# Where VectorE computes the shift of the last layer norm: before or after the next block's statistics

## The chip, the cores and the metric

The kernel runs on one core of one Trainium2 chip. The metric is the device time of one execution, in microseconds (us). A profiled execution has a time of its own; its span runs from its first to its last instruction. An instruction's engine is PE (TensorE), ACT (ScalarE), DVE (VectorE), POOL (GpSimd) or SP (SyncE, which issues DMAs only).

## The reference, cut to what matters

The program is one transformer block for 16 sequences of 512 tokens with 128 features: a latent attention with a decay, a causal attention, and a mixture of eight experts of which each token takes two. What the change touches is the very last step. In the terms of the kernel, for each token:

```
s   = h + y0 + y1                       # residual and the rows of the token's two experts
out = (s - mean(s)) / sqrt(var(s) + 1e-5) + x1
```

## The kernel before, in words

Two attention programs and the experts' program run one after the other. The experts' program (`experts_program`, from line 968) has a preparation stage (normalise, route and scatter the rows), 39 tiles of expert products, and a last stage, which sums, normalises and stores. The change is in the last stage, in the program of VectorE.

The last stage works through 16 blocks (one sequence each, 512 tokens as 128 partitions x 4 x 128 numbers; BATCH is 16, QT is 4). No tool schedules it: each engine has its own loop, and semaphores tie the loops together. For block n:

- SP, lines 1140 to 1152: loads y0 (L1142) and y1 (L1143) into one of three pairs of buffers. From n = 3 on it then waits for `out_ready` of block n-3 and stores that block (L1146, the last three in L1149); only behind this store come the loads of block n+1. Each of the three transfers is 256 KB.
- DVE, `sum_up(n)`: first add (L1491, h + y0) and second add (L1495, + y1). Then `shift(n-1)` (L1501), which makes -mean x rstd of the block before, 128x4 numbers. Then the statistics (L1510, four `bn_stats`) and the aggregation (L1515, four `bn_aggr`) of block n.
- POOL: variance plus epsilon (L1576, "small", 128x4), the power -0.5 (L1580, "pow", 128x4), then `close(n-1)` (L1571), which adds x1 to the normalised block before, 128x512.
- ACT: four activations (L1289) that normalise block n with shift and rstd.

So block n goes DVE adds, statistics, aggregation, POOL small, POOL pow, DVE shift, ACT norm, POOL close, SP store. The small tensors (moments, small, shift, rstd, statistics) have two buffers each, the sum `acc` has four.

The waits of DVE in this stage: a first add for its y0 and for the store of block n-4; a second add for its y1; `shift(n)` for `out_rstd` (pow of block n) and for ACT to have normalised block n-2; the aggregation of block n, in the kernel before, for `shift(n-2)`, which reads the moments that are overwritten. POOL's pow of block n waits for ACT to have normalised block n-2; `close(n)` waits for ACT to have normalised block n.

Of the kernel before, what the change touches and what calls it, by code (L numbers as in the profile page):

```python
# [70 lines left out]
def wait(eng, sem, value):  # L71

    if isinstance(value, int) and value <= 0:
        return
    eng.wait_ge(sem, value)
# [892 lines left out]
def experts_program(nc, t):  # L968
# [4 lines left out]
    with ctx:  # L973
# [6 lines left out]
        def sem(name):  # L980
            return ctx.enter_context(nc.semaphore(name))
# [109 lines left out]
        out_rstd, out_shift, out_normed = sem("out_rstd"), sem("out_shift"), sem("out_normed")  # L1091
# [202 lines left out]
        def _(dve):  # L1294
# [193 lines left out]
            def sum_up(n):  # L1488
                dve.wait_ge(y0_loaded[n % 3], 16 * (n // 3 + 1))
                wait(dve, out_stored[n % 4], 16 * (n // 4))  # L1490
                nc.vector.tensor_tensor(acc[n % 4][:, :, :], h_all[:, n, :, :], y0[n % 3][:, :, :], ALU.add)\  # L1491
                  .then_inc(first_added, 1)
                dve.wait_ge(first_added, n + 1)
                dve.wait_ge(y1_loaded[n % 3], 16 * (n // 3 + 1))
                nc.vector.tensor_tensor(acc[n % 4][:, :, :], acc[n % 4][:, :, :], y1[n % 3][:, :, :], ALU.add)\  # L1495
                  .then_inc(second_added, 1)

            def shift(n):
                dve.wait_ge(out_rstd, n + 1)
                wait(dve, out_normed, n - 1)  # L1500
                nc.vector.scalar_tensor_tensor(out=shift2[n % 2][:, :], in0=mom2[n % 2][:, :, 0], scalar=-1.0,  # L1501
                                               in1=rstd2[n % 2][:, :], op0=ALU.mult, op1=ALU.mult).then_inc(out_shift, 1)

            for n in range(BATCH):
                sum_up(n)
                if n > 0:
                    shift(n - 1)
                dve.wait_ge(second_added, n + 1)
                for c in range(QT):
                    last = nc.vector.bn_stats(bn2[n % 2][:, c, :], acc[n % 4][:, c, :])  # L1510
                last.then_inc(out_stats, 1)
                dve.wait_ge(out_stats, n + 1)
                wait(dve, out_shift, n - 1)
                for c in range(QT):
                    last = nc.vector.bn_aggr(mom2[n % 2][:, c, :], bn2[n % 2][:, c, :])  # L1515
                last.then_inc(out_moments, 1)
            shift(BATCH - 1)

        @block.gpsimd
# [406 lines left out]
```

## Time and profile before

| what | value |
|---|---|
| median of 3 runs | 2786.31 us (2782.33 to 2788.38) |
| profiled execution, its own time | 2767.14 us |
| its span | 2765.4 us |
| busy, share of the span | PE 74%, DVE 66%, ACT 56%, POOL 45% |
| last stage | about 2679 us to the end of the span |

The profiled execution is 19.17 us shorter than the median of the runs and 1.7 us longer than its span. The shares of busy time are those of the whole program. PE does nothing in the last stage. A row of the timeline gives start, length, engine, line, operation, tensors (output<-input), shape and count; in brackets stands how long the engine sat idle before it and who ended that. "SPq" is a DMA being issued. A start slightly before the end of the row above is an overlap of two instructions on one engine.

### The profile page before, as it was taken

The numbers are of one execution on the slowest core, as the hardware profiler recorded it, in microseconds if no ns is written. First come the engines' busy times: TensorE is split into PE (matmuls) and PEld (weight loads), VectorE is DVE, ScalarE is ACT, GpSimd is POOL, SyncE is SP. The second block draws the span as 40 slices with busy tenths as digits, with TensorE's granted clock in tenths as the row PEclk, the third lists the DMA queues.
The fourth block names the chain that finished last, engine by engine and source line by source line (L and its number), as shares of the span: only waits on it lengthen the run. The fifth ranks groups of instructions, "written<-read, shape, count | busy, mean of one in ns | idle before, by whom it ended". The sixth has DMA issues, their size and how long they took to land. (4 is left out here: it accounts for less than half of the span.)

```text
span 2765.4 us, 60471 instructions
## 1 busy us (share of the span) xinstructions
PE 2046.2 (74%) x15467; PEld 879.2 (32%) x15467; DVE 1815.1 (66%) x6236; ACT 1539.5 (56%) x2969; POOL 1234.3 (45%) x2050
## 2 busy tenths in 40 slices
PE   2888888888888888898889888888861111599960
PEld 1233222222222222322222222222221111488850
DVE  3788878787878777676667667666623332466656
ACT  1687777777777777765556556555631111244423
POOL 1354545454545454443334333333314555455556
PEclk9999999999999999998999989998975555799985
DMA  4334444443444444243233423342214000332224
GB/s 117 97 106 111 110 103 113 107 122 99 115 106 106 107 105 105 69 93 75 66 75 87 83 63 70 83 96 63 63 28 168 29 28 30 105 114 89 76 72 141
DMA packets 246413, 248.53 MB, mean 90 GB/s; under 512 B 21750, under 2 KB 216136, under 8 KB 245896
## 3 DMA queue, kind: packets, MB, share of 16 engines
q1 hardware_dynamic: 236968, 225.80, 32.2%
q0 software_dynamic: 9088, 18.89, 2.1%
q8 instruction: 111, 1.82, 0.3%
q14 instruction: 246, 2.02, 0.2%
HBM read 130.95 MB, written 115.20 MB: 89 GB/s over the span
## 5 line engine op out<-in xcount | busy, mean ns | idle before, releaser
L615 ACT ACTIVATE probs<-score_b 128x640 f32<-128x640 f32 (+4 forms) x2048 | 1117.4, 569 | 617.3 <-PE score_b L470 337.6
L742 DVE CUSTOM_DVE_ANT_0 junk<-score_a,decay 128x512 bf16<-128x512 f32 x1024 | 683.1, 686 | 225.9 <-PE score_a L447 213.5
L447 PE MATMUL score_a<-near 48*128 48x512 bf16 x1552 | 602.5, 401 | 228.9 <-DVE maxima L742 156.1
L488 PE MATMUL heads_sum<-probs,values 128*9 128x256 f32 (+3 forms) x6144 | 538.1, 454 | 0.1
L470 PE MATMUL score_b<-near 51*128 51x512 bf16 x1024 | 378.2, 409 | 44.7 <-ACT probs L615 37.6
L447 PEld LDWEIGHTS score_a<-near 48*128 48x128 bf16 x1552 | 144.7, 94 | 768.9 <-DVE maxima L742 532.2
L742 DVE CUSTOM_DVE_ANT_0 junk<-score_a,causal 128x128 bf16<-128x128 f32 (+3 forms) x528 | 252.0, 487 | 171.2 <-PE score_a L447 144.5
L868 POOL TENSOR_SCALAR_AFFINE_SELECT probs<-probs 128x512 f32<-128x512 f32 x256 | 163.5, 639 | 414.6 <-ACT probs L615 414.2
L861 POOL TENSOR_SCALAR_AFFINE_SELECT probs<-probs 128x512 f32<-128x512 f32 x256 | 176.1, 688 | 366.8 <-ACT probs L615 366.7
L464 PE MATMUL score_b<-near 51*128 51x128 bf16 (+3 forms) x1024 | 305.4, 307 | 1.7 <-ACT probs L615 0.4
L466 PE MATMUL score_b<-far 51*128 51x512 bf16 (+3 forms) x1024 | 294.5, 302 | 0.0
L742 DVE CUSTOM_DVE_ANT_0 junk<-score_b,causal 128x128 bf16<-128x128 f32 x496 | 235.3, 487 | 87.5 <-PE score_b L447 84.7
L1562 POOL DMA_INDIRECT returned_rows<-y_out,rows x156 | 152.9, 980 | 148.8 <-DVE y_out L1466 111.4
L1547 POOL DMA_INDIRECT gathered_rows<-picked,target x128 | 129.0, 1008 | 134.0 <-issue 133.2
L488 PEld LDWEIGHTS heads_sum<-probs,values 128*9 128x9 f32 x6144 | 118.2, 90 | 221.0 <-issue 204.9
L1165 PE MATMUL turn_ps<-eye,picked 128*128 128x128 f32 x64 | 17.8, 434 | 228.3 <-DVE picked L1329 228.3
L742 DVE DVE_READ_ACCUMULATOR2_ANT maxima<- 128x1 f32 x2048 | 168.6, 82 | 0.0
L447 PE MATMUL score_b<-near 48*128 48x512 bf16 x496 | 164.3, 402 | 1.6 <-DVE maxima L742 1.1
L863 POOL TENSOR_SCALAR_AFFINE_SELECT probs<-probs 128x512 f32<-128x512 f32 x256 | 163.4, 638 | 0.0
L1282 ACT ACTIVATE gated<-gate_ps 128x512 f32<-128x512 f32 x117 | 69.7, 595 | 156.7 <-PE gate_ps L1206 155.3
L470 PEld LDWEIGHTS score_b<-near 51*128 51x128 bf16 x1024 | 81.6, 94 | 183.3 <-ACT probs L615 157.1
L934 POOL TENSOR_TENSOR parts<-scaled,parts 128x512 bf16<-128x512 f32 x96 | 111.1, 1157 | 51.2 <-ACT parts L646 51.1
(200 smaller groups left out, 3098.9 us busy)
## 6 DMA issues: line engine op xcount, KB each, us to landing
near<-split_terms SPq DMA_DIRECT2D x128, 384.0 KB, 7.9
split_terms<-parts SPq DMA_DIRECT2D x96, 384.0 KB, 3.1
split_terms<-parts SPq DMA_DIRECT2D x96, 256.0 KB, 3.1
far<-split_terms SPq DMA_DIRECT2D x256, 96.0 KB, 2.5
split_terms<-parts SPq DMA_DIRECT2D x96, 128.0 KB, 3.3
rows<-gathered_rows SPq DMA_DIRECT2D x39, 264.0 KB, 2.7
x_in<-in_x SPq DMA_DIRECT2D x32, 256.0 KB, 3.2
rows<-returned_rows SPq DMA_DIRECT2D x32, 256.0 KB, 3.4
```

Of the source, the lines that this page charges most:

```text
L447: nc.tensor.matmul(ps[:, 0:keys], head_rows(par, Q_UP, h, TERM_ROWS)[:, P * qt:P * (qt + 1)], head_rows(par, K_DOWN, h, TERM_ROWS)[:, 0:ke ...
L464: nc.tensor.matmul(ps[:, SEQ - cut:SEQ], head_rows(par, K_DOWN, h, ROWS)[:, keys], head_rows(par, Q_UP, h, ROWS)[:, 0:cut], start=True, st ...
L466: nc.tensor.matmul(ps[:, SEQ:2 * SEQ - P * kt], head_rows(par, K_UP, h, ROWS)[:, keys], head_rows(par, Q_DOWN, h, ROWS)[:, P * kt:SEQ], st ...
L470: nc.tensor.matmul(ps[:, SEQ:2 * SEQ], head_rows(par, K_DOWN, h, ROWS)[:, keys], head_rows(par, Q_UP, h, ROWS)[:, :], start=True, stop=True)\
L488: last = nc.tensor.matmul(heads_sum[32 * j:32 * j + HD + 1, first:end], values[par][:, kt, HEADS_PER_GROUP * g + j, :], probs[:, slot, at: ...
L615: nc.scalar.activation(probs[:, u, 0:wide], score_b[u % 2][:, first:first + wide], ACT.Exp).then_inc(b_exped, 1)
L742: nc.vector.tensor_tensor_reduce(out=junk[:, u % 4, 0:keys], in0=ps[:, 0:keys], in1=table, scale=1.0, scalar=NEG, op0=op, op1=ALU.max, acc ...
L861: nc.gpsimd.affine_select(out=low, in_=low, compare_op=ALU.is_ge, fill=0.0, base=0, pattern=[[0, HEADS_PER_GROUP], [-1, P]], channel_multi ...
L863: nc.gpsimd.affine_select(out=high, in_=high, compare_op=ALU.is_ge, fill=0.0, base=-1, pattern=[[0, HEADS_PER_GROUP], [1, P]], channel_mul ...
L868: nc.gpsimd.affine_select(out=diag, in_=diag, compare_op=ALU.is_ge, fill=0.0, base=0, pattern=[[0, HEADS_PER_GROUP], [1, P]], channel_mult ...
L1547: nc.gpsimd.indirect_dma_start(t["gathered"], bass.IndirectOffsetOnAxis(ap=target[n % 2][:, k, c:c + 1], axis=0), picked[n % 2][k][:, c, : ...
L1562: nc.gpsimd.indirect_dma_start(t["returned"], bass.IndirectOffsetOnAxis(ap=rows[i % 8][:, c, TOKEN_AT:TOKEN_AT + 1].bitcast(U32), axis=0), ...
```

## The change

VectorE computes the shift of block n-1 behind the statistics and aggregation of block n instead of ahead of them. The aggregation no longer waits for the shift of block n-2 (which is now an earlier instruction of the same engine and stays in order) but for POOL to have made rstd of block n-2, whose chain reads the same moments. Nothing is added or left out.

```diff
             for n in range(BATCH):
                 sum_up(n)
-                if n > 0:
-                    shift(n - 1)
                 dve.wait_ge(second_added, n + 1)
                 for c in range(QT):
                     last = nc.vector.bn_stats(bn2[n % 2][:, c, :], acc[n % 4][:, c, :])
                 last.then_inc(out_stats, 1)
                 dve.wait_ge(out_stats, n + 1)
-                wait(dve, out_shift, n - 1)
+                wait(dve, out_rstd, n - 1)
                 for c in range(QT):
                     last = nc.vector.bn_aggr(mom2[n % 2][:, c, :], bn2[n % 2][:, c, :])
                 last.then_inc(out_moments, 1)
+                if n > 0:
+                    shift(n - 1)
             shift(BATCH - 1)
```

## Rows read from the trace of the kernel before

**Rows 1.** Chain of work that ended last, 2676 to 2700 us: start, length, what

```profile
2683.16 0.70 DVE acc L1495
...
2689.51 1.45 POOL out_rstd L1580
2690.96 1.23 POOL acc L1571
2692.20 1.26 issue
...
2693.50 0.57 POOL out_small L1576
...
2694.16 1.45 POOL out_rstd L1580
2695.61 1.23 POOL acc L1571
```

**Rows 2.** Timeline, one steady period of the last stage

```profile
2690.94 1.26 POOL L1571 TENSOR_TENSOR acc<-acc,x_all 128x512 f32<-128x512 f32 x1
2691.00 1.22 DVE L1501 SCALAR_TENSOR_TENSOR out_shift<-out_moments,out_rstd 128x4 f32<-128x4 f32 x1 [0.93 <-POOL out_rstd L1580]
2692.14 0.86 DVE L1510 BATCH_NORM_STATS2 out_bn<-acc 128x6 f32<-128x128 f32 x4
2692.22 0.36 SPq L1146 DMA_DIRECT2D out<-acc  x1
2692.25 1.65 ACT L1289 ACTIVATE acc<-acc,out_shift,out_rstd 128x128 f32<-128x128 f32 x4 [3.00 <-DVE out_shift L1501]
2692.62 0.52 SPq L1142 DMA_DIRECT2D rows<-returned_rows  x1
2693.03 0.38 DVE L1515 BATCH_NORM_AGGREGATE out_moments<-out_bn 128x2 f32<-128x6 f32 x4
2693.19 0.65 SPq L1143 DMA_DIRECT2D rows<-returned_rows  x1
2693.33 0.66 DVE L1491 TENSOR_TENSOR acc<-h_all,rows 128x512 f32<-128x512 f32 x1
2693.50 0.57 POOL L1576 TENSOR_SCALAR out_small<-out_moments 128x4 f32<-128x4 f32 x1 [1.30 <-DVE out_moments L1515]
2694.02 0.69 DVE L1495 TENSOR_TENSOR acc<-acc,rows 128x512 f32<-128x512 f32 x1
2694.16 1.45 POOL L1580 TENSOR_TENSOR out_rstd<-out_small,half 128x4 f32<-128x4 f32 x1
```

**Rows 3.** Busy time by stretch: length, then PE, PEld, DVE, ACT, POOL; clock, DMA share, GB/s

```profile
2690.96:2751.34 60.38, 0.00 (x0) 0.00 (x0) 47.41 (x143) 21.40 (x52) 42.37 (x41) 0.50 0.52 161
...
2683.00:2687.00 4.00, 0.00 (x0) 0.00 (x0) 3.21 (x11) 0.00 (x0) 1.66 (x2) 0.50 1.04 295
```

**Rows 4.** Timeline, the first blocks of the last stage

```profile
2685.09 0.66 DVE L1491 TENSOR_TENSOR acc<-h_all,rows 128x512 f32<-128x512 f32 x1
2685.26 0.57 POOL L1576 TENSOR_SCALAR out_small<-out_moments 128x4 f32<-128x4 f32 x1 [7.84 <-DVE out_moments L1515]
2685.78 0.69 DVE L1495 TENSOR_TENSOR acc<-acc,rows 128x512 f32<-128x512 f32 x1
...
2687.41 0.16 DVE L1501 SCALAR_TENSOR_TENSOR out_shift<-out_moments,out_rstd 128x4 f32<-128x4 f32 x1 [0.94 <-POOL out_rstd L1580]
```

**Rows 5.** Timeline, the end of the last stage

```profile
2753.87 0.23 POOL L1576 TENSOR_SCALAR out_small<-out_moments 128x4 f32<-128x4 f32 x1 [1.30 <-DVE out_moments L1515]
2754.19 1.04 POOL L1580 TENSOR_TENSOR out_rstd<-out_small,half 128x4 f32<-128x4 f32 x1
...
2758.24 1.26 POOL L1571 TENSOR_TENSOR acc<-acc,x_all 128x512 f32<-128x512 f32 x1 [1.78 <-ACT acc L1289]
```

**Rows 6.** One line's instructions, L827, statistics of an earlier stage: ns min/median/max

```profile
L827 DVE BATCH_NORM_STATS2 y_bn<-y x64: 274/282/295, 168.9 to 1185.8; 128x6 f32<-128x128 f32 x64
```

**Rows 7.** Timeline, POOL and DVE beside each other at 437 us

```profile
436.95 0.48 DVE L827 BATCH_NORM_STATS2 y_bn<-y 128x6 f32<-128x128 f32 x2
...
436.87 0.64 POOL L861 TENSOR_SCALAR_AFFINE_SELECT probs<-probs 128x512 f32<-128x512 f32 x1 [1.46 <-ACT probs L615]
```

**Rows 8.** Tile "rows", last stage: all loads from issue to landing

```profile
DMA to landing us min/median/max: 2.9/3.4/4.6
```

## The prediction

> **What bounds the kernel now.** I read the chain of waits first, then the timeline of the last stage, then its busy times. The change touches one stage, so the program's own shares of busy time say nothing. The chain of work [rows 1] shows the last stage as a repeating figure in which POOL's close follows its pow, then 1.26 us that the chain calls "issue", then small, then pow. One period runs from 2690.96 to 2695.61: 4.65 us. From the end of block 1's pow at 2690.96 to the end of block 14's at 2751.34 there are 13 of them in 60.38 us, 4.645 each [rows 3].
>
> The timeline [rows 2] shows what the "issue" is. When pow ends, two instructions start: POOL's close at 2690.94, 1.26 long, and DVE's shift at 2691.00, 1.22 long. The same shift took 0.16 where no close ran [rows 4]. It ends 0.02 behind the close: DVE is held up until POOL is done. The statistics of the next block are queued behind that shift. So a period is: shift until 2692.22 (1.26), statistics and aggregation until 2693.41 (1.19), 0.09 to small, small 0.57, 0.09, pow 1.45; sum 4.65. No engine is full: of 60.38 us DVE is busy 47.41 and POOL 42.37 [rows 3], and DVE's 3.65 a period hold 1.06 of being held up.
>
> It goes the other way too. Small took 0.57 and ended 0.08 behind the end of the first add (2693.99); alone it takes 0.23. Pow took 1.45 and ended 0.90 behind the end of the second add (2694.71); alone 1.04 [rows 2, 5]. So adds and shift on one side, and small, pow and close on the other, take turns; about 0.14 of an instruction's start-up passes while it is held up.
>
> The Trainium skill says why, "SBUF — State Buffer", section "SBUF: two separate sides": GpSimd and VectorE share a pair of ports, held for a whole instruction by whoever starts first, and VectorE wants it for an instruction with two SBUF inputs or in a two-port mode. By that rule adds and shift conflict with POOL and the one-input statistics don't; the trace agrees, as far as the rows below go.
>
> **Do statistics and aggregation conflict?** That decides the price. In the last stage they hardly meet a POOL instruction. The nearest row is L827, the same operation on the same shape: at 436.95 two of them took 0.48 inside a POOL instruction of 0.64 that had started 0.08 earlier [rows 7], and over all 64 the longest was 295 ns, the median 282 [rows 6]. An instruction that was held up would show here. I take them as free of conflict; the other end is a rival below.
>
> **The change part by part.**
>
> Removed: the shift ahead of the statistics, hence the 1.26 us (less 0.08 overlap) in which these waited for a close. Small and pow of block n no longer wait for pow(n-1) plus close(n-2).
>
> Moved: one shift of 0.16 a block, no DMA. Queued behind it are the adds of the next block. It waits for the pow of its block, which in the layout below ends before the aggregation does, so nothing.
>
> The changed wait: the aggregation of block n wants rstd of n-2, made a whole period before. Nothing; its cover is that period.
>
> The new period, laid out with t = 0 at the end of shift(n-1). First add of n+1: -0.08 to 0.58. Second: 0.61 to 1.30. Small of n ends during the first add or 0.08 behind it, at 0.66; pow is held up to 1.30 and ends 0.90 later, at 2.20. Statistics and aggregation of n+1 go beside it, 1.33 to 2.58 (0.86 + 0.38 and a gap). ACT normalises n-1 from 0.03 to 1.68. Close(n-1): 2.18 to 3.44. Shift(n) would be ready at 2.5, is held up by the close, and ends at 3.46. **The turn-taking alone gives 3.46**: adds 1.35, pow's 0.90, close 1.26, handovers. If pow gets in between the adds instead, the second add ends at 2.03 and the shift at 3.41: about the same. DVE's own work is 0.16 + 0.66 + 0.69 + 0.86 + 0.38 = 2.75.
>
> What is late next is the load. The loads of block n+3 leave behind the store of n-1, which leaves when close(n-1) ends [rows 2] (close ends 2692.20, y0 issued 2692.62, y1 2693.19). That is t = 3.44, y0 at 3.86, y1 at 4.43. With 3.45 to landing (the median of all loads is 3.4 [rows 8], and y1 leaves behind y0) and 0.09 until DVE starts, the second add of n+3 can go at 7.97. In the layout it is due at 0.61 + 2T. So 2T = 7.36, **T = 3.68**. I take 3.68, not 3.46, since load times are rows of this stage. At 4.6 to landing, the most seen [rows 8], T would be 4.25. Those ends, 3.46 and 4.25, make the range. The bandwidth holds: 768 KB a period are 214 GB/s at 3.68, and 295 GB/s were moved between 2683 and 2687 [rows 3].
>
> The start: the second add of block 1 ends at 2686.47 [rows 4]; its statistics now follow at once and aggregation ends at 2687.74, not 2688.77. Shift(0) 0.16, adds of block 2 until 2689.12, pow(1) ends at 2690.02. Before: 2690.96. Saved: 0.9.
>
> The end: from the end of pow(14) to the end of the last close there were 2751.34 to 2759.50, 8.16 us [rows 3, 5]. After, from the layout with pow(14) at 2.20: close(13) to 3.44, small and pow (0.23, 1.04, gaps) of block 15 to 4.78, beside which ACT normalises 14 until 5.14; then ACT normalises 15 until 6.80, and the last close ends at 8.14. That is 5.94. Saved: 2.2.
>
> **Sum:** 13 x (4.645 - 3.68) = 12.5, plus 0.9 and 2.2: **15.6 us less**. Against the profiled execution's own 2767.14 that is 2751.5; it stood 19.2 below the median, for no reason that the profile shows, so I take the same difference from the median: 2786.31 - 15.6 = **2770.7**. With T = 3.46 it is 18.5 less (2767.8), with T = 4.25 8.2 less (2778.1). No part of the kernel but the last 86 us changes.
>
> By the skill's rule, with adds and shift in the lock and statistics out of it, the sum is this one. Without any turn-taking small would end at 0.32, pow at 1.45, close at about 3.0, and the loads alone would set T.
>
> **Rivals.**
>
> *Statistics and aggregation take turns with POOL too.* Then a period is DVE's 2.75 plus POOL's 0.08 + 0.90 + 1.12, 4.85, less up to three hidden start-ups of 0.14: 4.4 to 4.9. Times 13 against 4.645, and with the 3.1 of start and end: from 6 us less to nothing. Middle 3 less, 2783.3: not to be told from no change. Against it: rows 6 and 7. For it: those are two-fold rows beside a one-input POOL instruction, not pow or close. Chance 9 in 100.
>
> *The loads become the bound and cost more than the shift did (slower).* Its place is SP's queue: the store of block n-1 stands ahead of the loads of n+3. By the formula, T = (3.91 + L)/2 with L the landing time of y1; it passes 4.645 at L = 5.4. To be 0.2% slower takes 13 periods longer by (5.6 + 3.1)/13 = 0.67, T = 5.31, so L = 6.7; with L = 7.0 T is 5.46 and the time 2786.3 + 13 x 0.81 - 3.1 = 2793.7. For it: loads crowd closer, and at the start, with six in flight, they took up to 4.6 against 2.9 at best [rows 8]. Against it: even then none came near 6.7, and a denser period has at most three in flight. Chance 3 in 100.
>
> *The move does nothing*: some other wait holds the statistics just as long. I find none: second add, buffer and rstd are all there. Chance 1 in 100, at 2786.3.
>
> **How the numbers follow.** The layout with its load bound has 87 in 100. A measurement of this kernel can tell about 0.2% (5.6 us) from no change. Of the 87, two fall within it, since three runs lay 6 us apart. Faster 0.85; same 2 + 9 + 1 = 0.12; slower 0.03. The range runs from 2767.8 to 2778.1 for the period's ends; with some 3 us of spread on the upper side, and 4 below for the base of the comparison, 2763.5 to 2781.0.
>
> **What would show it right or wrong.** Right: shift rows behind the aggregations; statistics starting 0.03 behind the second add; from the end of the first close to the end of the last about 52.5 us (13 x 3.68 + 5.94 - 1.24) instead of 67.3; the pow still about 0.4 longer than alone; waits of adds for "DMA rows<-returned_rows", which before appear at the first block only; statistics at 270 to 295 ns beside pow and close. If the statistics grow to 400 ns and more there, the first rival holds. If adds wait more than 1 us a block for loads and landings exceed 5 us, the second. If the span before 2679 us moves by more than a few us, the comparison is not of this change alone.

## The result and the profile after

Over 16 runs of each kernel the changed one takes 2755.20 us (2743.90 to 2771.45) and the one before 2777.57 (2761.36 to 2788.38). The ratio is 0.9923, 95% interval 0.9903 to 0.9943: about 21.4 us less, between 16 and 27. The direction was forecast. The size was too small (15.6), and 2755.20 lies below the range of 2763.5 to 2781.0.

Two things make single times a poor guide. The three runs that the prediction started from lay high: the same kernel's median over 16 is 8.7 us lower. And a run's time goes with the TensorE clock it was granted: the changed kernel's fastest run had a mean of 0.891 of full speed, its slowest 0.879, 27.6 us apart. The profiled execution of the changed kernel got 0.884 (before: 0.888), and its last stage starts 15.7 us later (2694.56 instead of 2678.86), with no edit there. So below I compare the **stage**, from the issue of the first y0 load to the end of the last close. TensorE does nothing in it. It took 80.64 us before (2678.86 to 2759.50) and takes 59.60 now (2694.56 to 2754.16): **21.04 us less**, which agrees with the ratio. Each of the two is one execution; e5 and e1 below, which differ from the two kernels only by the place of a store and by one wait, come within 0.5 us of them.

Busy time of two stretches of the changed kernel (length; PE, PEld, DVE, ACT, POOL; clock, DMA share, GB/s), the first from the end of the first close to the end of block 13's, the second the stage:

```profile
2707.17:2749.30 42.13, 0.00 (x0) 0.00 (x0) 35.36 (x142) 21.41 (x52) 36.55 (x39) 0.50 0.75 231
2694.56:2754.16 59.60, 0.00 (x0) 0.00 (x0) 44.34 (x176) 26.29 (x64) 45.71 (x48) 0.50 0.68 207
```

Thirteen periods from close to close took 42.13 us, 3.24 each, against 4.645 before, there from pow to pow [rows 3]. The stage's saving falls into the three terms of the prediction's sum. From the first load to the end of pow of block 1: 12.10 before, 11.37 now, 0.73 saved (0.9 forecast). From there to the end of pow of block 14, 13 periods: 60.38 before, 41.64 now, 18.74 saved (12.5 forecast). From there to the last close: 8.16 and 6.59, 1.57 saved (2.2 forecast). Sum 21.04.

The timeline of the changed kernel, first where loads are still early, then further on:

```profile
2706.27 0.91 DVE L1501 SCALAR_TENSOR_TENSOR out_shift<-out_moments,out_rstd 128x4 f32<-128x4 f32 x1
2707.11 0.68 DVE L1491 TENSOR_TENSOR acc<-h_all,rows 128x512 f32<-128x512 f32 x1
...
2707.82 0.69 DVE L1495 TENSOR_TENSOR acc<-acc,rows 128x512 f32<-128x512 f32 x1
2707.96 1.45 POOL L1580 TENSOR_TENSOR out_rstd<-out_small,half 128x4 f32<-128x4 f32 x1
...
2709.39 1.25 POOL L1571 TENSOR_TENSOR acc<-acc,x_all 128x512 f32<-128x512 f32 x1
2709.46 0.38 DVE L1513 BATCH_NORM_AGGREGATE out_moments<-out_bn 128x2 f32<-128x6 f32 x4
2709.75 0.91 DVE L1501 SCALAR_TENSOR_TENSOR out_shift<-out_moments,out_rstd 128x4 f32<-128x4 f32 x1
...
2710.81 0.69 DVE L1491 TENSOR_TENSOR acc<-h_all,rows 128x512 f32<-128x512 f32 x1
2710.92 1.48 POOL L1580 TENSOR_TENSOR out_rstd<-out_small,half 128x4 f32<-128x4 f32 x1
...
2746.53 1.04 POOL L1580 TENSOR_TENSOR out_rstd<-out_small,half 128x4 f32<-128x4 f32 x1
2746.64 0.69 DVE L1491 TENSOR_TENSOR acc<-h_all,rows 128x512 f32<-128x512 f32 x1 [0.47 <-DMA rows<-returned_rows]
2747.49 0.69 DVE L1495 TENSOR_TENSOR acc<-acc,rows 128x512 f32<-128x512 f32 x1 [0.15 <-DMA rows<-returned_rows]
2747.94 1.36 POOL L1571 TENSOR_TENSOR acc<-acc,x_all 128x512 f32<-128x512 f32 x1 [0.37 <-ACT acc L1289]
```

The first period shown is the prediction's layout to the tenth: pow held up by the second add (1.45), close behind it, shift held up by the close (0.91 from an earlier start), 3.48 from shift to shift. From block 3 on it is different. The adds wait for their loads, so pow no longer meets the second add ahead of it. Of the twelve pows of blocks 3 to 14, six start ahead of the first add and take 1.04, the length alone (as at 2746.53). The other six start 0.11 to 0.21 behind the start of a first add, are held up by that one, and take 1.39 to 1.48 (as at 2710.92). Either way pow is done about when ACT is: eleven of the twelve closes of blocks 2 to 13 start 0.07 or 0.08 behind the end of ACT's normalisation, the twelfth 0.12. The shift takes 0.13. The waits of the stage say the same (who waited for whom: us in total, times, longest). Before, only the first add and the second add of block 0 waited for loads (12.8 and 0.3 us):

```profile
DVE acc L1491 <- DMA rows<-returned_rows: 16.3, 12, 12.7
...
POOL acc L1571 <- ACT acc L1289: 2.9, 8, 0.4
DVE acc L1495 <- DMA rows<-returned_rows: 2.4, 11, 0.5
DVE out_shift L1501 <- POOL out_rstd L1580: 1.4, 1, 1.4
```

The chain of work of the changed kernel names the new bound (start, length, what):

```profile
2730.01 0.34 SPq L1146
2730.35 0.04 issue
2730.39 0.52 SPq L1142
2730.92 0.04 issue
2730.96 3.48 DMA rows<-returned_rows
...
2734.53 0.70 DVE acc L1495
...
2735.47 0.67 DVE out_bn L1508 x3
...
2736.55 0.06 DVE out_shift L1501
2736.60 0.02 issue
2736.63 1.66 ACT acc L1289 x4
2738.28 0.07 issue
2738.35 1.35 POOL acc L1571
2739.70 0.02 issue
2739.72 0.34 SPq L1146
```

From store to store it is 2739.72 - 2730.01 = 9.71 us: store issue, y0 issue, y1 to landing, second add, statistics, aggregation, shift, norm, close, and again a store. A close of block k releases the loads of block k+4, and these lead through shift and norm of block k+3 to close of k+3. The ring therefore spans three blocks, and 9.71 / 3 = 3.24 is the measured period. That three periods add up to the ring says little by itself; what says more is that in the chain each link starts when the one before it ends, and e7 below, which makes the ring longer. POOL stands close behind the ring: at 2726.72 the chain passes for one period through small, a pow of 1.39 and a close, 3.28 us, instead of through the loads.

### The profile page after: what moved, and what is told of

Its sections match the earlier page's. It is cut to its first block and busy times, and to the rows that moved or that the text cites. A ratio compares the mean times of both kernels' runs of the same rounds, so it can differ in the third digit from the quotient of the medians.

```text
span 2760.0 us, 60471 instructions
## 1 busy us (share of the span) xinstructions
PE 2063.8 (75%) x15467; PEld 884.3 (32%) x15467; DVE 1803.1 (65%) x6236; ACT 1540.0 (56%) x2969; POOL 1224.9 (44%) x2050
## 5 line engine op out<-in xcount | busy, mean ns | idle before, releaser
L488 PE MATMUL heads_sum<-probs,values 128*9 128x256 f32 (+3 forms) x6144 | 546.2, 460 | 0.1
```

The lines of the kernel that those rows point to most:

```text
L488: last = nc.tensor.matmul(heads_sum[32 * j:32 * j + HD + 1, first:end], values[par][:, kt, HEADS_PER_GROUP * g + j, :], probs[:, slot, at: ...
```

## The experiments

After the result my theory was: (1) the old order costs what the shift's hold-up costs; (2) with early loads, turn-taking makes the period 3.46 to 3.48; (3) with late loads the ring makes it 3.24, *shorter*, because adds that wait for a load let pow and shift through. e5 to e7 were chosen when e1 to e4 were known. Rivals stand in the expectations. Each kernel ran once, with single times between 2750 and 2784 us, which the granted clock spreads more than the edits do; stage and period are worked out from each run's trace as above; the period is the mean of the 14 from the first close to that of block 14, by which the kernel before has 4.59 (its last one is shorter) and the changed one 3.24.

| kernel | period | stage | shift, median us |
|---|---|---|---|
| before | 4.59 | 80.64 | 1.22 |
| changed | 3.24 | 59.60 | 0.13 |
| e1 old wait | 3.22 | 59.15 | 0.13 |
| e2 store later | 3.44 | 62.08 | 0.91 |
| e3 one-input shift, old order | 3.24 | 60.55 | 0.16 |
| e4 shift between | 3.70 | 66.27 | 1.22 |
| e5 store later, old order | 4.59 | 80.79 | 1.22 |
| e6 one-input shift, store later | 3.34 | 61.14 | 0.13 |
| e7 second store | 3.43 | 61.92 | 0.13 |

**e1: the second edit alone undone.**

```diff
-                wait(dve, out_rstd, n - 1)
+                wait(dve, out_shift, n - 1)
```

> The changed kernel with the aggregation's old wait (for the shift of block n-2, now an earlier instruction of the same engine). Stage time below is from the first y0 load's issue to the end of the last close: 80.6 us in the kernel before, 59.6 in the changed one; a period is the mean from close to close. Both theories: the move alone is the gain, stage 59.6 +- 0.5, period 3.24. If the new wait carried part of it, the stage would be longer by more than 1 us.

Stage 59.15, period 3.22: within the 0.5 us. The changed wait is worth nothing that shows here, the move is the gain.

**e2: loads set free.** The store of block n-4, not n-3, is issued behind the loads of block n.

```diff
-                if n > 2:
-                    sp.wait_ge(out_ready, n - 2)
-                    sp.dma_start(tokens(t["out"], n - 3), acc[(n - 3) % 4][:, :, :]).then_inc(out_stored[(n - 3) % 4], 16)
-            for n in range(BATCH - 3, BATCH):
+                if n > 3:
+                    sp.wait_ge(out_ready, n - 3)
+                    sp.dma_start(tokens(t["out"], n - 4), acc[(n - 4) % 4][:, :, :]).then_inc(out_stored[(n - 4) % 4], 16)
+            for n in range(BATCH - 4, BATCH):
```

> The changed kernel, with each block's store issued one block later, behind the loads of the next, so that loads no longer wait for the latest close. Theory 1 (a ring of 9.7 us per three blocks: close, store issue, load issue, landing, second add, statistics, aggregation, shift, norm, close sets 3.24, and turn-taking on the shared ports costs more when loads are early): adds no longer wait for loads, but the engines fall into the layout in which pow is held up by the second add and shift by close, so the period is 3.46 and the stage 62.3, some 2.7 us longer than the changed kernel. Theory 2 (the ring is the only bound): the period falls to what POOL or VectorE need, 2.7 to 2.9, stage 53 to 55. Theory 3 (the prediction's: loads at 3.68 are tied to the phase): 3.46, but then the changed kernel would have stood at 3.68, which it did not.

Stage 62.08, and from pow of block 1 to pow of block 14 thirteen periods of 3.47 to 3.48: theory 1. One period in its timeline:

```profile
2720.84 0.68 DVE L1491 TENSOR_TENSOR acc<-h_all,rows 128x512 f32<-128x512 f32 x1
...
2721.55 0.69 DVE L1495 TENSOR_TENSOR acc<-acc,rows 128x512 f32<-128x512 f32 x1
2721.69 1.45 POOL L1580 TENSOR_TENSOR out_rstd<-out_small,half 128x4 f32<-128x4 f32 x1
...
2723.11 1.26 POOL L1571 TENSOR_TENSOR acc<-acc,x_all 128x512 f32<-128x512 f32 x1
2723.18 0.38 DVE L1513 BATCH_NORM_AGGREGATE out_moments<-out_bn 128x2 f32<-128x6 f32 x4
2723.48 0.91 DVE L1501 SCALAR_TENSOR_TENSOR out_shift<-out_moments,out_rstd 128x4 f32<-128x4 f32 x1
2724.31 0.68 DVE L1491 TENSOR_TENSOR acc<-h_all,rows 128x512 f32<-128x512 f32 x1
```

From block 1 on no add waits, and yet the period is 0.23 longer than where they wait. Every pow but the last is held up by a second add, and the shifts of blocks 1 to 14 each by a close. The pattern holds itself: the thirteen periods are alike.

**e3: the old order, with a shift that reads one input.**

```diff
-                nc.vector.scalar_tensor_tensor(out=shift2[n % 2][:, :], in0=mom2[n % 2][:, :, 0], scalar=-1.0,
-                                               in1=rstd2[n % 2][:, :], op0=ALU.mult, op1=ALU.mult).then_inc(out_shift, 1)
+                nc.vector.reduce_max(shift2[n % 2][:, :], mom2[n % 2][:, :, :], AX.X).then_inc(out_shift, 1)
```

> The kernel before, old order, but the shift is an instruction with one SBUF input (the maximum of mean and variance, so mean and rstd are left out of it); its waits stay. Theory 1 (two-input instructions take turns with GpSimd, and that hold-up of 1.06 us a block is what the old order cost): the shift takes 0.16 to 0.2 beside the close, statistics follow at once, period 3.6 to 3.7, stage 65 to 67. Rival (any VectorE instruction that starts in a close is held up): shift still 1.2, period 4.65, stage 80.6.

The mechanism is confirmed, the size missed: every shift takes 0.15 or 0.16, but the stage is 60.55, not 65 to 67. Its timeline:

```profile
2724.80 1.26 POOL L1570 TENSOR_TENSOR acc<-acc,x_all 128x512 f32<-128x512 f32 x1
2724.86 0.16 DVE L1501 TENSOR_REDUCE out_shift<-out_moments 128x4 f32<-128x8 f32 x1 [0.33 <-POOL out_rstd L1579]
2724.94 0.67 DVE L1509 BATCH_NORM_STATS2 out_bn<-acc 128x6 f32<-128x128 f32 x3
```

The same place and the same close as in [rows 2], and the shift isn't held up. So nearly all that the old order cost, 20.1 of 21.0 us, is that hold-up and what queued behind it. I had counted every pow at 1.45; six of the sixteen took 1.04, with adds waiting for loads as in the changed kernel.

That e3's 3.24 equals the period of the changed kernel is chance. Its chain of work stays on POOL from block to block, and no load is on it:

```profile
2704.22 1.04 POOL out_rstd L1579
2705.26 1.24 POOL acc L1570
...
2706.73 0.23 POOL out_small L1575
...
2707.04 1.41 POOL out_rstd L1579
```

In the old order the ring of the loads has no statistics and no aggregation in it, since the shift stands ahead of them. My estimate from the chain of the changed kernel is 9.71 - 1.29 = 8.42, a third of which is 2.8. What sets e3 is the other loop: pow, shift, statistics, aggregation, small and again pow, with pow at 1.04 to 1.50 according to whether an add is ahead of it.

**e4: the shift between statistics and aggregation.**

```diff
+                if n > 0:
+                    shift(n - 1)
                 dve.wait_ge(out_stats, n + 1)
...
-                if n > 0:
-                    shift(n - 1)
```

> The changed kernel with the shift between statistics and aggregation of the next block. The shift is still held up by the close, now with the aggregation behind it, and small and pow behind that. Theory 1: close 1.26, then aggregation 0.38, small, pow 1.04 and the waits between them: period about 3.76, stage 67.4. Rival (it is enough that the statistics go ahead): period at most 3.3, stage about 60.

Stage 66.27 (67.4 expected), thirteen periods of 3.72 to 3.75 but for one of 3.86: as theory 1 has it. Letting the statistics go ahead is not enough; the aggregation must go too, since POOL's chain waits for it.

**e5: e2's edit on the kernel before.**

> The kernel before, old order, with each block's store issued one block later, behind the loads of the next. Control for the store's place. Both theories: the old order is not set by loads, so period 4.64 and stage 80.6 +- 0.5, all shifts of 1.22 us kept. If the store's place acted by itself, the stage would differ by more than 1 us.

Stage 80.79, shifts at 1.22 as before. In the old order, where loads are early in any case, the store's place does nothing.

**e6: e2's and e3's edits on the changed kernel.**

> The changed kernel with the store one block later and the shift as an instruction with one SBUF input (maximum of mean and variance: mean and rstd are left out of it). Theory 1 (what sets 3.475 with early loads is turn-taking: pow behind the second add, shift behind close): without the shift's hold-up of 0.78 us the period falls only by the part that the rest of the loop does not fill, to about 3.38, stage 60.8, since pow and the close behind it stay late. Rival (the shift's hold-up alone sets it): the period falls to VectorE's own 2.75 to 2.9, stage 52 to 55.

Stage 61.14, steady periods of 3.40, the rival is out. The timeline shows who takes the shift's place:

```profile
2720.07 1.26 POOL L1570 TENSOR_TENSOR acc<-acc,x_all 128x512 f32<-128x512 f32 x1
...
2720.43 0.13 DVE L1501 TENSOR_REDUCE out_shift<-out_moments 128x4 f32<-128x8 f32 x1
2720.48 1.40 DVE L1491 TENSOR_TENSOR acc<-h_all,rows 128x512 f32<-128x512 f32 x1
```

The shift passes beside the close; the first add behind it, the next instruction with two inputs, is held up (1.40 instead of 0.66 to 0.69).

**e7: the ring made longer, and no engine's work.**

```diff
                     sp.dma_start(tokens(t["out"], n - 3), acc[(n - 3) % 4][:, :, :]).then_inc(out_stored[(n - 3) % 4], 16)
+                    sp.dma_start(tokens(t["h"], n - 3)[:, 0:1, 0:16], acc[(n - 3) % 4][:, 0:1, 0:16]).then_inc(second_stored[(n - 3) % 4], 16)
...
                 wait(dve, out_stored[n % 4], 16 * (n // 4))
+                wait(dve, second_stored[n % 4], 16 * (n // 4))
```

The second hunk makes the first add that reuses the buffer wait for the small store too. The waits of this run show none on it: they name the loads.

> The changed kernel with a second, small store (16 numbers a partition, to a buffer that is no longer read) issued between each block's store and the next loads. It takes no engine time, only some 0.38 us of the queue of SP. Theory 1 (ring of three blocks): the ring grows by 0.38 from 9.7, the period by 0.13 to 3.33 to 3.37, the stage by 1.8 to 61.4. Rival (loads have slack, something else sets 3.24): stage 59.6 +- 0.5.

The SP queue of this run:

```profile
2720.80 0.34 SPq L1147 DMA_DIRECT2D out<-acc  x1
2721.18 0.43 SPq L1148 DMA_DIRECT2D kept_h<-acc  x1
2721.66 0.57 SPq L1143 DMA_DIRECT2D rows<-returned_rows  x1
```

The second store took 0.43 + 0.05 of the queue rather than 0.38; a third of that on 3.24 is 3.40. Measured 3.43, stage 61.92, 2.3 longer. Loads have no slack: the rival is out. The rest lies in the closes. Where adds come later, more closes meet a second add: of those of blocks 2 to 13 eleven took 1.28 to 1.78 here, and five 1.34 to 1.44 in the changed kernel, the others 1.26 (the longest period, 3.79, has the close of 1.78). On this run's chain, with a close of 1.44 in it, the ring from store to store is 10.30 (2717.44 to 2727.74), a third of which is 3.43.

## Why the prediction was right or wrong

**Right: what bounded the kernel before.** The shift held up by the close, with statistics behind it. e3 takes only the hold-up away and saves 20.1 of the 21.0 us, though what then sets its period is not what sets it in the changed kernel.

**Right: statistics and aggregation are free of conflict.** In the changed kernel the 64 statistics, many now beside pow or close, took 273 to 296 ns, median 276, and four aggregations 0.38, as before (0.38 beside a close at 2709.46). The first rival is out.

**Right: the layout of turn-taking.** It gave 3.46. The first two periods of the changed kernel and the thirteen of e2 are 3.47 to 3.48. The sign that pow would stay 0.4 longer than alone came in half of the periods of the changed kernel only.

**Right: the changed wait costs nothing** (e1), and the loads become what is late next.

**Wrong: the load term, the step "2T = 7.36, T = 3.68".** It kept the layout rigid and stacked the loads on it: a second add "due at 0.61 + 2T" behind a close that ends at 3.44, counted from the end of a shift. Both places hold only while loads are early; blocks 0 and 1 have 3.46 and 0.64. In blocks 2 to 13 the close ends 3.01 to 3.20 behind the shift, 3.07 in the mean, since it follows ACT and no longer a pow that the second add held up. And the second add starts 1.01 to 1.39 behind the shift, 1.18 in the mean, since behind a late add the shift no longer has to wait for a close. From close to second add it is 4.58 in the mean, where the prediction has 4.53. Its own formula with these places gives (3.07 + 4.58 - 1.18) / 2 = 3.24. The two costs, turn-taking and late loads, don't add: the one replaces the other. What limits a loop with a load in it is the ring divided by the blocks that it spans: 9.71 / 3 = 3.24. Every part of it was readable before the change: 0.02 + 0.36 + 0.04 and 0.57 to the issue of y1 [rows 2], 3.45 to landing [rows 8], then 0.09, 0.69, 0.86, 0.38, 0.16, 1.65, 0.08 and 1.26: 9.61, and with small gaps about 9.7. From pow to pow the 13 periods were 3.20 each (41.64 / 13), so the term missed 0.48 a period, 6.2 us. Start and end were forecast 0.2 and 0.6 too large, which leaves the difference of 5.4 (21.04 against 15.6).

**Wrong: 3.46 as the best case.** The range took turn-taking for a floor. It is one pattern into which the engines fall when nothing else staggers them; in e2, whose loads come early, the stage is 2.5 us *longer* than in the changed kernel, whose loads come late. e7, with later loads still, shows that this has an end: there the ring is longer and the stage with it.

**Wrong: the base.** The median of three runs stood 8.7 us above that of sixteen. I noticed that the profiled execution was 19.2 us below it, and still allowed only 4 us on the lower side. Had the load term been right, 2786.3 - 21.0 = 2765.3 would have been inside the range and still 10 above the result. With the base of sixteen runs and the load term as it was, the forecast would have been 2762.0 and the lower end of the range 2754.8, just below the result. It took both errors to leave the range.

**The slower rival** had the right place, the store ahead of the loads in SP's queue, and the wrong price: the longest landing was 5.1 us, among the loads issued together at the start; behind them none took over 4.3, and those of y1 on the chain took 3.4 to 3.6.

## What to carry to other kernels

When two engines take turns on something, look at what is queued behind the instruction that loses: a shift of 0.16 us cost 1.4 us a block while the statistics stood behind it; moved behind the work that POOL waits for, it no longer holds that work up. To find the next bound, divide each closed ring of waits by the number of blocks that it spans and take the largest; don't add a late load to a layout that was drawn with early ones. And test a "floor" before it closes a range: a wait can improve how two engines interleave.

## What the runs showed of the hardware

**Pow does not keep its turn for its whole length.** In the changed kernel's rows above, pow runs from 2746.53 for 1.04, and the first add, with two SBUF inputs, from 2746.64 for 0.69: each at its length alone, one beside the other. The Trainium skill, "SBUF — State Buffer", section "SBUF: two separate sides", says that whoever starts first has the shared pair for the whole instruction. For close, whose shift ends with it, the trace agrees; for pow on 128x4 numbers it does not, and the measurement decides. How long pow does keep its turn can be read from the adds that start right behind it. In the changed kernel, e1 and e3 five of them started 0.01 to 0.05 us behind the start of a pow and took 0.73, 0.72, 0.72, 0.70 and 0.69: all ended 0.74 behind that start. From 0.05 on they took 0.69, their length alone. An add held up by a close ends 0.55 behind the close (e6), so my estimate is that pow lets go 0.74 - 0.55 = 0.19 us after its start, with 0.85 of its 1.04 still to run. Likely it has read its few inputs by then and computes afterwards; no run here shows what it does.

**Who is held up goes by the inputs.** Beside the same close a shift with two inputs took 0.91 to 1.22 and a reduction with one 0.13 to 0.16 (e3, e6). The reduction is another operation too; statistics and aggregation, also with one input, kept their lengths as well.
